# Expert tiles of 128 rows in place of 256, one scattered table of row numbers, and eight rotating x tiles

## The edit

Expert tiles have 128 rows: 47 of them, 16 and 15 and 16 to three streams, one of which walks down from the last tile. Weights come in three gathers a tile, of 16 KB in each partition. Expert 0 and now also expert 15 are loaded during attention. The table of row numbers is read back whole, and a product with one-hot columns picks the row numbers of each tile. Rows have eight buffers in place of four, and those of the first four tiles are gathered ahead of all weights. Eight x slots rotate in place of sixteen x tiles held; all of x is spilled and read back at the end. The order of SyncE's issues changes with that.

```diff
-XG = ((0, 1), (1, 2), (2, 4), (4, 10), (10, 16))
-NTL = 31
-NTA = 11
-EW = 256
-NPC = 8
-NPD = 4
+NXS = 8
+XG = ((0, 1), (1, 2), (2, 4), (4, 8))
+EW = 128
+LA, LB, LC = 16, 15, 16
+NTL = LA + LB + LC
+NHB = 8
+def walk():
+    order = [(0, 0, 0), (1, 0, NTL - 1)]
+    for k in range(LB):
+        order += [(0, k + 1, k + 1), (1, k + 1, NTL - 2 - k), (2, k, LA + k)]
...
         def sp_prog(sp):
+            for n, (lo, hi) in enumerate(XG):
+                if n >= 2:
+                    sp.wait_ge((d_wk, d_wv)[n - 2], 16)
+                for t in range(lo, hi):
+                    sp.dma_start(out=xs(t), in_=xr[:, t, :]).then_inc(d_x[t], 16)
+            sp.wait_ge(s_cst, 4)
+            sp.dma_start(out=tab_d.rearrange("(p k) c -> p (k c)", p=128), in_=u_sb).then_inc(d_pre, 16)
...
+            def keep_x(t):
+                sp.wait_ge(s_bx, 2 * t + 2)
+                sp.dma_start(out=xsp_d[t * 128:(t + 1) * 128, :], in_=xs(t)).then_inc(d_sp[t % NXS], 16)
+            for i in range(-1, NT + 2):
+                if i + 1 < NT:
+                    turn(i + 1)
+                if 2 <= i:
+                    keep_row(i - 2)
+                if 3 <= i:
+                    keep_x(i - 3)
+                if 4 <= i <= NXS + 3:
+                    sp.wait_ge(d_sp[i - 4], 16)
+                    sp.dma_start(out=xs(i - 4), in_=xr[:, i - 4 + NXS, :]).then_inc(d_x[i - 4], 16)
-            for t in range(4):
-                turn(t)
-            for t in range(NT + 1):
-                if t < NT:
-                    sp.wait_ge(s_rsv, 5 * t + 5)
-                    sp.dma_start(out=h2d_d[t * 128:(t + 1) * 128, :], in_=h2b[t % 2]).then_inc(d_h2[t % 2], 16)
-                if t + 4 < NT:
-                    turn(t + 4)
-                if 1 <= t <= NSP:
-                    sp.wait_ge(s_bx, 2 * t)
-                    sp.dma_start(out=xsp_d[(t - 1) * 128:t * 128, :], in_=xs(t - 1)
-                                 ).then_inc(d_sp[0 if t <= NLO else 1], 16)
...
+                if i == 1:
+                    load_gu(1, E - 1)
                 if i == NT - 2:
                     gp.wait_ge(s_q, 2 * NT)
                     load_gu(0, 0)
                     load_dn(0, 0)
+                    gp.wait_ge(s_Gm, 4 * NT)
+                    gp.wait_ge(s_T0, 2 * NT)
+                    load_dn(1, E - 1)
...
             def gather_gu(n, h):
-                for q in range(4 * h, 4 * h + 4):
-                    gp.indirect_dma_start(
-                        out=gu_w[st_][:, 2048 * q:2048 * (q + 1)], out_offset=None, in_=wgu_d,
+                gp.indirect_dma_start(
+                    out=gu_w[st_][:, 8192 * h:8192 * (h + 1)], out_offset=None, in_=wgu_d,
...
+            for n in range(4):
+                gather_h(n)
+            gp.wait_ge(s_wix, 6)
...
+            for n in (0, 1, 4):
+                for h in range(2):
+                    gather_gu(n, h)
+                gather_dn(n)
+            for n in range(4, NHB):
+                gather_h(n)
...
+            def pick_ids():
+                pe.wait_ge(d_tab, 16)
+                pe.wait_ge(s_pick, 2)
+                pairs = tabs.rearrange("k (h p c) -> k h p c", h=2, c=2)
+                for h in range(2):
+                    for c in range(2):
+                        mm = pe.matmul(psum[BP0][:, 0:NTL], pairs[:, h, :, c], pick[:, h * NTL:(h + 1) * NTL],
+                                       start=(h == 0 and c == 0), stop=(h == 1 and c == 1))
+                mm.then_inc(s_sel, 1)
...
-                for f in range(2):
+                for f in range(4):
                     for dc in range(NC8):
+                        w0 = g * 8192 + dc * 512 + f * 128
                         rhs = hxT[n % 2][:, dc * EW:(dc + 1) * EW]
...
             for n in range(NTL):
+                gate_up(n, 0)
+                if n + 1 < NTL:
+                    x_transpose(n + 1)
+                gate_up(n, 1)
+                if n >= 1:
+                    down(n - 1)
+            down(NTL - 1)
```

More of the change, by code:

```diff
@@ L20 @@
 NC8 = 8
-XG = ((0, 1), (1, 2), (2, 4), (4, 10), (10, 16))
-NLO = 10
-NSP = 13
-NTL = 31
-NTA = 11
-EW = 256
-REG = 2048
-NPC = 8
-NPD = 4
-BIG = 1.0e6
+NXS = 8
[3 more added lines that the diff above has]
+NTL = LA + LB + LC
+NH2 = 2
+NHB = 8
+BIG = 1.0e6
+def walk():
+    order = [(0, 0, 0), (1, 0, NTL - 1)]
+    for k in range(LB):
+        order += [(0, k + 1, k + 1), (1, k + 1, NTL - 2 - k), (2, k, LA + k)]
+    following = [None] * NTL
+    for n, (st, _, _) in enumerate(order):
+        for m in range(n + 1, NTL):
+            if following[n] is None and order[m][0] == st:
+                following[n] = m
+    return order, following
 def build():
@@ L102, in build @@
         wsame = place("wsame", NTL, F32)
[L103 to L108, removed]
+        tbn = place("tbn", NTL, F32)
+        slb = place("slb", 2 * NT, F32)
+        wpi_i = place("wpi_i", NTL * 2, I32)
+        wdi_i = place("wdi_i", NTL, I32)
+        ids_i = place("ids_i", NTL, I32)
         cnt3 = place("cnt3", 3 * E, F32)
         off_m = top[0]
-        x_hi = place("x_hi", (NT - NLO) * D, F32)
-        off_x = top[0]
-        x_lo = place("x_lo", NLO * D, F32)
+        x_slot = [place(f"x{i}", D, F32) for i in range(NXS)]
+        off_c = top[0]
+        top[0] = off_c + 2 * NC8 * D * 2
         def xs(t):
-            return x_lo[:, t * D:(t + 1) * D] if t < NLO else x_hi[:, (t - NLO) * D:(t - NLO + 1) * D]
+            return x_slot[t % NXS]
         hst = [place(f"hst{i}", D, BF16) for i in range(2)]
@@ L151, in build @@
         ks_sb = place("ks_sb", H, F32)
-        h2b = [place(f"h2b{i}", D, BF16) for i in range(2)]
+        h2b = [place(f"h2b{i}", D, BF16) for i in range(NH2)]
         h2T = place("h2T", D, BF16)
@@ L173, in stream @@
             return place(name + "_gu", 2 * NC8 * D, BF16), place(name + "_dn", NC8 * D, BF16)
[L174 to L177, removed]
+        gu_w, dn_w = zip(stream("sa", off_w), stream("sc", off_c), stream("sb", off_o))
         top[0] = off_m
+        hblk = [place(f"hblk{i}", D, BF16) for i in range(NHB)]
         hxT = [place(f"hxT{i}", NC8 * EW, BF16) for i in range(2)]
-        bias_f = [place(f"bias_f{i}", 16, F32) for i in range(2)]
[L181 to L187, removed]
+        gated = [place(f"gated{i}", D, BF16) for i in range(2)]
+        outst = [place(f"outst{i}", D, BF16) for i in range(4)]
+        assert top[0] <= off_c
+        top[0] = off_e
+        ltri = place("ltri", E * E, F32)
+        btab = place("btab", 16 * E, F32)
+        oneh = place("oneh", NTL * E, F32)
+        tabs = place("tabs", 512, BF16)
+        pick = place("pick", 2 * NTL, BF16)
+        cmp = place("cmp", NTL * E, F32)
+        btmp = place("btmp", 16 * E, F32)
+        bias_f = [place(f"bias_f{i}", 16, F32) for i in range(2)]
         g1 = [place(f"g1_{i}", 512, BF16) for i in range(2)]
@@ L190, in build @@
         u1 = [place(f"u1_{i}", 512, BF16) for i in range(2)]
-        gated = [place(f"gated{i}", 2 * D, BF16) for i in range(2)]
-        outst = [place(f"outst{i}", D, BF16) for i in range(2)]
         end_e = top[0]
[L194 to L199, removed]
+        x_back = [gu_w[0][:, 2048 * t:2048 * (t + 1)].bitcast(F32) for t in range(8)] + [
+            dn_w[0][:, 2048 * t:2048 * (t + 1)].bitcast(F32) for t in range(4)] + [
+            gu_w[1][:, 2048 * t:2048 * (t + 1)].bitcast(F32) for t in range(4)]
+        y_in = [gu_w[1][:, 1024 * k:1024 * (k + 1)] for k in range(8, 16)] + [
+            dn_w[1][:, 1024 * k:1024 * (k + 1)] for k in range(8)] + [
+            gu_w[2][:, 1024 * k:1024 * (k + 1)] for k in range(16)]
         assert max(end_a, end_e) <= nc.sbuf_usable_end, (end_a, end_e)
+        order, following = walk()
         s_iota = sem("s_iota")
@@ L212, in build @@
         d_wg = sem("d_wg")
-        d_x = [sem(f"d_x{i}") for i in range(len(XG))]
+        d_x = [sem(f"d_x{i}") for i in range(NXS)]
         s_lnv = sem("s_lnv")
@@ L278, in build @@
         s_bx = sem("s_bx")
-        d_sp = [sem("d_spa"), sem("d_spb")]
-        d_ids = sem("d_ids")
+        d_sp = [sem(f"d_sp{i}") for i in range(NXS)]
         s_ix = sem("s_ix")
-        d_idg = sem("d_idg")
-        s_idt = sem("s_idt")
-        s_idT = sem("s_idT")
+        s_wix = sem("s_wix")
+        s_six = sem("s_six")
         s_ids = sem("s_ids")
@@ L289, in build @@
         d_dn = [sem("d_dna"), sem("d_dnc"), sem("d_dnb")]
-        d_h = [sem(f"d_h{i}") for i in range(4)]
-        s_oh = sem("s_oh")
+        d_h = [sem(f"d_h{i}") for i in range(NHB)]
         s_bo = sem("s_bo")
@@ L346, in turn @@
                                        ).then_inc(d_hT[t % 2], 16)
[L347 to L354, removed]
@@ L383, in sp_prog, with keep_row @@
[L383 to L387, removed]
+            def keep_row(t):
+                sp.wait_ge(s_rsv, 5 * t + 5)
+                sp.dma_start(out=hs_d[t * 128:(t + 1) * 128, :], in_=h2b[t % NH2]).then_inc(d_hs[t % NH2], 16)
```

(177 more changed lines are left out.)

334 lines of the change are left out of this document (129 added, 205 removed).

## The computation

```python
x = x + delta_net(layernorm(x)) @ Wout        # 16 heads of 64, T = 2048, D = 1024
#   err = v_t - W k_t;  W += beta_t * err k_t^T;  o_t = W q_t
h = layernorm(x)
logits = h @ Wg.T + bg                        # 16 experts
top_vals, top_idx = top_k(logits, 2);  rw = softmax(top_vals)
gate, up = split(h @ Wgu[e] + bgu[e])         # 1024 -> 2 x 1024
gate = min(gate, 7);  up = clip(up, -7, 7)
y_e = ((up + 1) * gate * sigmoid(1.702 * gate)) @ Wd[e] + bd[e]
x = x + sum over the two experts of rw * y_e
```

## The kernel as it stood

| | before |
|---|---|
| time, median of 3 (us) | 1738.72 (1728.18 to 1743.91) |
| profiled execution: time / span (us) | 1727.15 / 1725.3 |
| PE, DVE, ACT, POOL busy | 75%, 52%, 30%, 32% |
| mean granted TensorE clock, both dies | 0.888, 0.881 |
| moved by DMA | 200.41 MB, of it 140.25 MB on the software queue |
| chain that ended last | PE 61%, DVE 10%, issue 8%, DMA 8% |

### Its profile

The page is one execution under the profiler, slowest core; times in us unless marked ns, Lnnn a source line. Parts: engine busy times, 40 slices in busy tenths (PEclk is TensorE's granted clock), DMA queues, the critical chain, the costliest instruction groups (busy, mean ns, idle before and its releaser), DMA issues.

```text
span 1725.3 us, 42889 instructions; the slowest of 8 cores (1681.9 to 1725.3 us)
## 1 busy us (share of the span) xinstructions
PE 1296.7 (75%) x17732; PEld 914.4 (53%) x17732; DVE 894.0 (52%) x2018; ACT 515.2 (30%) x1075; POOL 558.3 (32%) x558
## 2 busy tenths in 40 slices
PE   0088978787888888562468988989889899889920
PEld 0056655555565666432346666666666666666710
DVE  1056666566777766443234444544544544544537
ACT  0034534344454445310112222222222222322300
POOL 1000010000000000213635655556555556555034
PEclk9988989889999999665689989999999999999965
DMA  9901011111111111853979997999999999699589
GB/s 176 230 11 21 18 30 30 30 30 30 30 30 30 37 30 30 97 95 64 168 126 171 182 163 120 168 172 153 163 195 168 179 165 154 113 158 179 139 262 298
DMA packets 108699, 200.41 MB, mean 116 GB/s; under 512 B 58184, under 2 KB 58440, under 8 KB 108000
## 3 DMA queue, kind: packets, MB, share of 16 engines
q0 software_dynamic: 63216, 140.25, 50.5%
q1 hardware_dynamic: 45296, 57.42, 11.0%
HBM read 447.05 MB, written 35.80 MB: 280 GB/s over the span
## 4 chain that ended last, share of the span: by engine, by line
PE 61%; DVE 10%; issue 8%; DMA 8%; ACT 4%; POOL 3%; another core or an unknown queue 2%; SPq 2%; POOLq 0%; DVEq 0%; ACTq 0%
PE pb L843 13%; PE pb L845 13%; PE pb L860 12%; PE pb L656 6%; PE pb L664 4%; DMA hblk<-h2d,ids_i 3%; DMA wq_sb<-wq 3%; PE pb L545 2%; PE pb L528 2%; PE pb L553 2%; PE pb L567 1%; DVE vch L964 1%; DVE tt L926 1%; PE pb L699 1%
## 5 line engine op out<-in xcount | busy, mean ns | idle before, releaser
L1435 ACT ACTIVATE u<-pb,bias_f 128x256 bf16<-128x256 f32 x248 | 104.0, 471 | 502.0 <-PE pb L845 282.3
L1262 DVE TENSOR_SCALAR g<-pb,bias_f 128x256 bf16<-128x256 f32 x248 | 108.4, 479 | 270.2 <-PE pb L843 149.9
L443 POOL TENSOR_TENSOR tt<-mt,idrep 128x512 bf16<-128x512 bf16 x32 | 36.8, 1150 | 612.2 <-DVE mt L980 612.2
L843 PE MATMUL pb<-hxT,sa_gu 128*128 128x256 bf16 x704 | 168.7, 284 | 25.3 <-issue 23.1
L845 PE MATMUL pb<-hxT,sa_gu 128*128 128x256 bf16 x704 | 168.9, 284 | 19.7 <-issue 19.3
L843 PE MATMUL pb<-hxT,sb_gu 128*128 128x256 bf16 x640 | 152.1, 282 | 12.7 <-issue 11.7
L845 PE MATMUL pb<-hxT,sb_gu 128*128 128x256 bf16 x640 | 152.4, 283 | 11.4 <-issue 11.0
L843 PE MATMUL pb<-hxT,sc_gu 128*128 128x256 bf16 x640 | 153.2, 284 | 9.5 <-issue 8.6
L845 PE MATMUL pb<-hxT,sc_gu 128*128 128x256 bf16 x640 | 152.4, 283 | 8.5 <-issue 8.3
L1332 ACT ACTIVATE mm<-pb 128x512 bf16<-128x512 f32 x160 | 95.0, 594 | 198.0 <-PE pb L545 172.2
L926 DVE TENSOR_TENSOR tt<-pb,tt 128x512 bf16<-128x512 f32 x160 | 109.3, 683 | 58.9 <-PE pb L567 49.8
(11 more groups left out here) (217 smaller groups left out, 2688.0 us busy)
## 6 DMA issues: line engine op xcount, KB each, us to landing
oed<-outst SPq DMA_DIRECT2D x62, 256.0 KB
xsp<-x_lo SPq DMA_DIRECT2D x10, 512.0 KB
h2d<-h2b SPq DMA_DIRECT2D x16, 256.0 KB, 2.0
sa_gu<-wgu POOLq DMA_DIRECT2D x8, 512.0 KB
sc_gu<-xsp SPq DMA_DIRECT2D x8, 512.0 KB, 9.2
out<-sc_gu SPq DMA_DIRECT2D x8, 512.0 KB
x_lo<-x SPq DMA_DIRECT2D x1, 3072.0 KB, 36.9
x_hi<-x SPq DMA_DIRECT2D x1, 3072.0 KB, 32.4
```

The lines of the kernel that those rows point to most:

```text
L843: mg = pe.matmul(psum[g % 2 * 2][:, f * EW:(f + 1) * EW], gu_w[st_][:, w0:w0 + 128], rhs, start=first, stop=last)
L1262: ve.tensor_scalar(out=g1[b][:, f * EW:(f + 1) * EW], in0=psum[2 * b][:, f * EW:(f + 1) * EW], scalar1=bias_f[n % 2][:, 2 * g + f:2 * g + ...
L1435: ac.activation(out=u1[b][:, f * EW:(f + 1) * EW], in_=psum[2 * b + 1][:, f * EW:(f + 1) * EW], func=AF.Identity, bias=bias_f[n % 2][:, 8 ...
```

## A guess before measuring

The prediction took the expert stage as largest, with PE and DMA near their limits, and DMA weight loads setting its new length. 1729 - 25 + 55 - 120 = 1639, less about 5 in serial parts: 1634 us, range 1570 to 1700.

## On the chip

Change in run time: +3.4%.

| | before | after |
|---|---|---|
| time, median (us) | 1733.45 (4 runs) | 1795.33 (1783.62 to 1799.78, 4 runs) |
| ratio to before | | 1.0343, 95% interval 1.0261 to 1.0426 |
| span of the profiled execution (us) | 1725.3 | 1782.1 |
| PE busy | 75% | 63% |
| mean granted TensorE clock, both dies | 0.888, 0.881 | 0.829, 0.825 |

The kernel became slower by 3.4%. Medians are of all executions, ratios and intervals of those alone that the second, slower state of the chip did not disturb. Where the time went is best seen by stage, as the mean of the 8 cores of each trace. "Attention" runs from the start of the first to the start of the last product with wk, "passage" from there to the first expert product, "experts" to the issue of the last store of expert rows, "combine" to the end.

What follows compares the result with a forecast made beforehand.

Steps and rivals of the forecast that it cites:

- 4 us in each of some 13 tiles, 50 us lost: Attention: transposes of hst start 9 us later, behind SyncE's wait for the x spill, exposing 4 us in some 13 tiles.
- 55 were forecast: Attention: 50 us lost to late transposes plus about 5 for loading expert 15 early.
- 5 us until it landed: Attention: a transpose starts about when its readers are due, so its 5 us are exposed.
- The strongest other way: Transposes under load cost 9 us a tile (+65 us), gathers get only 150 GB/s (+100 us and more waits): 1800 us.
- the sum started from 1729 us: Whole kernel: the time before the change, from which the forecast gains and losses were counted.
- 25 us forecast: Start: only eight x tiles precede the first transpose and the last group waits for wv, not wq; 25 us saved.
- 120 us forecast: Expert stage: gain of 120 us, from 850 to 730 us.
- the forecast had 530: Expert stage, TensorE's part: 11.2 us for a 128-row tile, 47 tiles 530 us.
- The forecast of 730 us for the stage: Expert stage: weight loads and rows at 175 GB/s take 715 us, about 730 with rounds holding no load or several.
- its value for before, 850 us: Expert stage before the change: taken to run from 805 to 1655, with the fill until 900.
- preloaded expert 15 and eight row buffers hide the fill: Start of the expert stage: the fill, which before lasted until 900, is hidden by the preload and row buffers.
- 5 us saved and nothing, forecast: Serial parts between the stages lose about 5 us of their time; the combine stays at 70 us.

## Looking back

### Why the prediction was wrong

**The main cause.** The change moved the issue of each tile's transposing DMA behind the wait for the spill of x. With that order alone put back, the changed kernel took 1686.65 us beside 1769.2 us of the kernel before (0.955), where the whole change was at 1.034. TensorE's waits for the transposes were 132.7 us beyond the first (mean of 8 cores), and with the order put back 1.5; attention went from 697.2 to 605.0 us. The two ratios come from different sittings, but in the sitting of the 1686.65 us a kernel that differs from it in the late issue of the transposes alone, ahead of the spill and the reload of x, took 1748.71 us, with attention at 671.6 us.

**The step that failed: "4 us in each of some 13 tiles, 50 us lost".** The forecast saw that the transposes would be issued some 9 us later and their landing exposed, but it put too little on it. The waits were 132.7 us, 10 us in each of 13 iterations, and attention as a whole grew by 112.6 us where 55 were forecast. The forecast gave a late transpose 5 us until it landed, near the 3.5 us of the early ones. But a late transpose is issued 1 to 2 us behind the scatter of row numbers, where an early one was issued some 8 us ahead of it. With nothing of x moving beside them, late transposes still landed after 12.3 us on core 5 (9.7 to 14.3; medians of 6.5 to 12.3 on the 8 cores), in one iteration the last 7 of them with the DMA engines at 0 GB/s; with the scatter moved to the middle of the iteration they landed after 3.0 us (3.0 to 3.3), and 44.9 us of waits were left, 3.5 in each of 13 iterations. So the late issue by itself was sized nearly right, and the terms left out were the scatter just ahead (58 us of waits) and the spill and reload of x just ahead (27 us of waits, 26 us of attention). The strongest other way that the prediction named had the size, 9 us a tile, but put it down to load, which is the smaller of the two.

The Trainium skill, in "DMA: Bandwidth & Descriptors", section "Queues, rings and completion order", says that a transfer's semaphore increment is a strongly ordered write, which lands only after every earlier write from that DMA engine, across its queues. The traces agree with that rule: the last packets of the transposes ended some 7 us ahead of their completion, and the completion came early once no scatter was just ahead.

**The scatter is not the whole loss.** With it alone moved in the changed kernel, waits fell by 60 us and attention by only 16, and the passage behind attention took 13 us more, so the mean span of the cores did not fall. Other waits of TensorE, which no instruction ends, rose from 10.9 to 44.5 us between 100 and 640 us. With the early order they were 37.9 us; that the long waits for late transposes had also covered some of them would fit, but was not tested. So the loss of 92 us of attention between late and early order is shown as a whole, and its parts are not additive. What makes the other waits stays open. Late transposes landed faster once 600 us had passed, after medians of 5.0 to 6.8 us by core with nothing of x beside them. In the changed kernel (core 5) the scatters themselves landed faster then too, after 6.8 in place of 12.8 us; why they did stays open.

**The whole difference of 161 us, 1795 in place of 1634.** In the mean of the cores attention is 57.6 us above its forecast, the expert stage 34.5, the passage 22.3, the start 11.5 and the combine 9.8. The slowest core grew by 21 us more than the mean, and the sum started from 1729 us where the runs gave 1733.45.

**Start: 25 us forecast, 13.5 measured.** TensorE began at 71.1 in place of 84.6 us. On core 5 the transpose was issued at 38.0 us in place of 66.9, but the instruction took 27.9 us in place of 12.9. The order of issues was read rightly, and the time of the instruction itself was left out. That it stood behind the x loads is read from that order; no run tested it.

**Experts: 120 us forecast, 85.5 measured.** From the first expert product to the last store the stage fell from 835.4 to 749.9 us. TensorE's part was sized rightly: with the early order and no weights loaded the stage took 528 us, where the forecast had 530, and a tile of 128 rows took 11.1 us. With the weights, 177 us of waits for them appear where before there was none to speak of. The forecast of 730 us for the stage is 20 us short; the other 15 us of the missing gain come from its value for before, 850 us, which counted the end of the passage in. On the slowest core the gather of the third tile, issued on the same queue behind the 6.3 MB of the third stream's first expert, landed after 44.5 us in the chain of waits, and TensorE waited 31.9 us for it:

```profile
967.42 44.51 DMA sa_gu<-wgu,wpi_i
```

So the step "preloaded expert 15 and eight row buffers hide the fill" failed too.

**Passage and combine: 5 us saved and nothing, forecast; 17.3 and 9.8 us lost, measured.** In the chain of waits of the slowest core of the changed kernel the last scatter lands after 28 us:

```profile
912.34 27.85 DMA tab<-pay,dst_i
940.25 4.27 DMA tabs<-tab
```

On the same core before it was 12.5 us. Loading expert 15's down weights only after the last scatter did not shorten it (the wait for the table was 38 us in place of 30, both with the early order of the transposes), so the cause stays open. In the combine three more tiles of x come back; no run tested that part.

### What to carry to other kernels

A program-order queue makes every wait in it a wait of all that is issued behind it: before a spill with a late input is put ahead of a transfer that feeds the next iteration, look when each input is ready, and issue in the order of need. Take the landing time of a moved transfer from its new neighbours, not from its old ones; small scattered writes just ahead of it count although they move almost no bytes. When the wait is then removed, check the length of its stage and of the next one as well as the wait: here moving the scatter took away 60 us of waits and 16 us of attention, and added 13 us to the passage.

### What the runs showed of the hardware

A transfer can be incomplete while the trace shows the DMA engines idle: 0.00 share and 0 GB/s from 457 to 464 us, with the transposes told complete only after it. Behind two scatters of 128 writes of 4 bytes the transposes landed after 12.3 us on core 5 (medians of 6.5 to 12.3 by core), with the scatters moved away after 3.0 (3.0 to 3.3). Matmuls with a weight load of their own for each 128 columns kept TensorE busy for all of 100 us at a granted clock of 1.00, 1372 of them (with 512-column ones among them).
